# The final sum of a top-2 expert layer: three engines in five blocks, and the expert results stored token first

## The chip, the cores and the metric

The kernel runs on one core of one Trainium2 chip. The metric is device time in microseconds (us), the median of repeated runs. One further execution was recorded by the hardware profiler; its views are what the text reads.

## The reference

The kernel computes one layer for 16 batches of 128 tokens with 128 features, all in float32: a cross attention with two softmaxes, and a feed-forward layer with eight experts, of which each token uses two.

```python
x = x + xattn(layernorm(x), ctx, ctx, ...)          # 16 heads of 8
xf = layernorm(x).reshape(-1, 128)                  # 2048 tokens
probs = softmax(xf @ gate_w)                        # 8 experts
vals, idx = top_k(probs, 2); vals = vals / sum(vals)
out = 0
for e in range(8):
    out = out + combine[:, e:e+1] * (silu(xf @ w1s[e]) @ w2s[e])
x = x + out
```

The change concerns the last line: for each token the residual `y`, plus the first expert's result times one share, plus the second expert's result times the other share.

## The kernel before

The attention runs over the 16 batches in a software pipeline. Each token's normalised row is then scattered twice into the DRAM array `slots`, sorted by expert, together with the number of the row in which its result is wanted (`home`). The expert layer works through 39 tiles of 128 such rows: load the tile and the expert's `w1`, transpose, two matmul stages with a silu between, copy the result to `ys`, and scatter the 128 rows of `ys` into the DRAM array `results` (`give_back`, line 558, on POOL's queue). `results` has 2 x 2048 rows of 128 floats; row `c * 2048 + b * 128 + s` holds the result of choice `c` for token `s` of batch `b`. Twelve `ys` buffers let the scatters lag.

The order of the end, by engine:

- SyncE (SP) waits for all scatters (line 422), then issues eight loads (line 425): for each of four blocks of four batches, choice 0 into `x_sb` and choice 1 into `ctx_sb` (both free by then, together named `got`). A block's two loads count on one semaphore, `got_loaded[n]`. Then, block by block, SP waits for `added` and issues the store of four batches of `y_sb` to the output (line 429).
- ScalarE (ACT), after one small exponential for the shares, waits for a block's loads and multiplies each batch of choice 1 by its share in place (line 1023), counting `weighed`.
- VectorE (DVE) computes the shares (`gc`, lines 1478 to 1482), waits for a block's loads, and for each batch adds choice 0 times its share to `y_sb` (line 1488, a scalar_tensor_tensor). Then it waits for ACT's four activations and adds choice 1 for the whole block (line 1492).
- POOL (GpSimd) has nothing to do after its last scatter.

All tokens of a batch lie in the 128 partitions; a batch is 128 columns.

Of the kernel before, what the change touches and what calls it, by code (L numbers as in the profile page):

```python
# [27 lines left out]
ALU = mybir.AluOpType  # L28
ACT = mybir.ActivationFunctionType
AX = mybir.AxisListType  # L30

B, S, D = 16, 128, 128
# [10 lines left out]
T = 128  # L43
TOP = 2
N_TOK = B * S
BLK = 512
NBLK = N_TOK // BLK
TPB = BLK // 128
REGION = N_TOK + T
N_TILE = (TOP * N_TOK + E * (T - 1)) // T  # L50
N_SPARE = N_TILE - TOP * N_TOK // T
# [24 lines left out]
def constants():  # L76

    ident = np.eye(128, dtype=np.float32)
    heads = (np.arange(128)[:, None] // HD == np.arange(H)[None, :]).astype(np.float32)
    basis = np.zeros((HD, HD), np.float64)  # L80
    for k in range(1, HD):
        basis[k - 1, :k] = 1.0
        basis[k - 1, k] = -k
        basis[k - 1] /= np.sqrt(k * (k + 1.0))
    helmert = np.kron(np.eye(H), basis.T).astype(np.float32)
    order = np.tile(np.arange(E, 0, -1, dtype=np.float32), (128, B))
    parts = {
        "ident": ident, "heads": heads, "helmert": helmert,
        "helmert_q": helmert.reshape(128, G, Q, HD).transpose(0, 2, 1, 3).reshape(128, 128),
        "order": order,  # L90
        "behind": -1.0 * (np.arange(128)[:, None] >= np.arange(128)[None, :]),
        "region": np.tile(np.arange(E) * REGION, (128, B)),
        "home": (np.arange(TOP * N_TOK) - TOP * N_TOK).reshape(TOP * B, S).T,
        "full": np.tile(np.arange(B) * T, E)[None, :],
        "upto": np.tril(np.ones((E, E))).reshape(1, E * E),
        "tile_no": np.repeat(np.arange(N_LAST), E)[None, :]}
    return {name: np.ascontiguousarray(np.concatenate([np.asarray(parts[p], np.float32) for p in names], axis=1))
            for name, names in PACKS.items()}
# [8 lines left out]
def build(nc, x, ctx, wq1, wk1, wq2, wk2, wv, wo, gain, gate_w, w1s, w2s,  # L107
          c_weights, c_routing, c_tiles,
          slots, results, out):
    with ExitStack() as stack:  # L110
        def sb(name, shape, dt=F32):
            return stack.enter_context(nc.sbuf_tensor(name, shape, dt))
# [4 lines left out]
        def sem(name):  # L117
            return stack.enter_context(nc.semaphore(name))
# [6 lines left out]
        y_sb = sb("y_sb", [128, B, D])  # L125
# [9 lines left out]
        def columns(tile, *widths):  # L135
            starts = np.cumsum((0, *widths)).tolist()
            return [tile[:, a:b] for a, b in zip(starts, starts[1:])]

        ident, heads, helmert, helmert_q = columns(weights_c, 128, H, 128, 128)
        order, behind, region, home = columns(routing_c, B * E, 128, B * E, TOP * B)  # L140
# [3 lines left out]
        home = home.rearrange("p (t b) -> p t b", b=B)  # L144
# [42 lines left out]
        gc = sb("gc", [128, 8, B])  # L187
# [27 lines left out]
        got = [x_sb, ctx_sb]  # L215
# [63 lines left out]
        shares = sem("shares")  # L279
# [22 lines left out]
        returned = [sem(f"returned{u}") for u in range(YS)]  # L302
        got_loaded = [sem(f"got_loaded{n}") for n in range(NBLK)]
        weighed = sem("weighed")
        added = sem("added")
        stored = sem("stored")

        NLOAD = 5
# [6 lines left out]
        def _(sp):  # L315
# [104 lines left out]

            for u in range(YS):
                sp.wait_ge(returned[u], 16 * len(range(u, N_TILE, YS)))
            for n in range(NBLK):
                for c in range(TOP):
                    sp.dma_start(got[c][:, TPB * n:TPB * n + TPB, :],
                                 results[c * N_TOK + BLK * n:c * N_TOK + BLK * n + BLK, :].rearrange("(b s) d -> s b d", s=S)).then_inc(got_loaded[n], 16)
            for n in range(NBLK):
                sp.wait_ge(added, (TPB + 1) * (n + 1))
                sp.dma_start(out[TPB * n:TPB * n + TPB, :, :].rearrange("b s d -> s b d"), y_sb[:, TPB * n:TPB * n + TPB, :]).then_inc(stored, 16)
            sp.wait_ge(stored, 16 * NBLK)  # L430

        @block.gpsimd
        def _(pool):
# [119 lines left out]
            def give_back(j):  # L553

                u = j % YS
                pool.wait_ge(dest_kept, j + 1)
                pool.wait_ge(ys_kept, j + 1)
                nc.gpsimd.indirect_dma_start(results, bass.IndirectOffsetOnAxis(dest[u][:, :], 0), ys[u][:, :], None,  # L558
                                             bounds_check=last_result, oob_is_err=False).then_inc(returned[u], 16)
# [3 lines left out]
            dispatch(3, 0, TOP * COLS)  # L563
            for j in range(4, N_TILE):
                give_back(j)

        @block.tensor
        def _(pe):
# [298 lines left out]
        def _(act):  # L867
# [149 lines left out]
            act.wait_ge(margins, 1)  # L1017
            nc.scalar.activation(gc[:, 5, :], gc[:, 4, :], ACT.Exp).then_inc(shares, 1)
            act.wait_ge(shares, 2)
            for n in range(NBLK):  # L1020
                act.wait_ge(got_loaded[n], 16 * TOP)
                for b in range(TPB * n, TPB * n + TPB):
                    nc.scalar.activation(got[1][:, b, :], got[1][:, b, :], ACT.Copy, scale=gc[:, 7, b:b + 1]).then_inc(weighed, 1)

        @block.vector
        def _(dve):
# [454 lines left out]
            settled()  # L1481
            nc.vector.tensor_tensor(gc[:, 7, :], gc[:, 5, :], gc[:, 6, :], ALU.mult).then_inc(shares, 1)

            for n in range(NBLK):
                here = slice(TPB * n, TPB * n + TPB)
                dve.wait_ge(got_loaded[n], 16 * TOP)
                for b in range(TPB * n, TPB * n + TPB):
                    nc.vector.scalar_tensor_tensor(out=y_sb[:, b, :], in0=got[0][:, b, :], scalar=gc[:, 6, b:b + 1],
                                                   in1=y_sb[:, b, :], op0=ALU.mult, op1=ALU.add).then_inc(added, 1)
                dve.wait_ge(weighed, TPB * (n + 1))  # L1490
                dve.wait_ge(added, (TPB + 1) * n + TPB)
                nc.vector.tensor_tensor(y_sb[:, here, :], y_sb[:, here, :], got[1][:, here, :], ALU.add).then_inc(added, 1)


# [23 lines left out]
```

## Time and profile before

| | us |
|---|---|
| median of 3 timed runs (320.01 to 320.23) | 320.15 |
| the profiled execution, its own time | 316.99 |
| span of the profiled execution, first to last instruction | 315.0 |

In the views, PE is TensorE, DVE VectorE, ACT ScalarE, POOL GpSimd, SPq the queue of SyncE. Starts are microseconds from the span's start. "L425" is line 425. `out<-in` names tiles. "x4" counts the instructions of a merged line; its time runs from the first one's start to the last one's end, unless the view says otherwise. Text in brackets is the idle time ahead of the instruction and what ended it.

### The profile page before, as it was taken

How to read it: one execution, taken by the hardware profiler on the slowest of the kernel's cores; microseconds unless marked ns; L12 is line 12 of the kernel's file. 1: busy time of each engine (PE TensorE's matmuls, PEld its weight loads, DVE VectorE, ACT ScalarE, POOL GpSimd, SP SyncE). 2: the span in 40 equal slices, each digit the busy share in tenths (PEclk: the TensorE clock that was granted, in tenths of full speed). 3: DMA queues.
4: the chain of work that ended last, by engine and by line, in shares of the span. 5: the costliest groups of instructions: out<-in, count | busy, mean ns of one | idle time of the engine just before them, and what ended most of it. 6: DMA issues, size and time to landing. Idle time of an engine off the chain costs nothing.

```text
span 315.0 us, 6891 instructions
## 1 busy us (share of the span) xinstructions
PE 261.0 (83%) x2020; PEld 207.8 (66%) x2020; DVE 191.3 (61%) x580; ACT 169.7 (54%) x399; POOL 130.2 (41%) x246
## 2 busy tenths in 40 slices
PE   0586799999999899999999887679998899999600
PEld 0464666776677567767776654359997899999500
DVE  6258858787887898868987979516720211111236
ACT  2223458776786686777776855543333333333324
POOL 5321204324331432475543546602477764444400
PEclk9999799999999999999999999958999999999955
DMA  4991011101110111111201210523767886675076
GB/s 107 297 286 33 2 37 36 37 16 24 37 34 3 39 33 29 27 47 44 63 10 37 53 37 27 178 75 101 184 181 201 237 233 183 180 200 147 9 217 182
DMA packets 40789, 30.75 MB, mean 98 GB/s; under 512 B 5157, under 2 KB 34603, under 8 KB 40754
## 3 DMA queue, kind: packets, MB, share of 16 engines
q1 hardware_dynamic: 38482, 26.11, 32.6%
q0 software_dynamic: 2272, 4.22, 3.8%
q8 instruction: 17, 0.28, 0.4%
q14 instruction: 18, 0.15, 0.2%
HBM read 19.60 MB, written 6.71 MB: 84 GB/s over the span
## 4 chain that ended last, share of the span: by engine, by line
PE 56%; DVE 11%; DMA 10%; issue 5%; SPq 5%; ACT 3%; POOL 3%; POOLq 0%; DVEq 0%
PE p_mix L815 11%; PE p_max L619 7%; PE p_v L643 6%; DVE nmax L1077 6%; PE p_b L826 5%; PE p_mix L632 5%; PE p_v L826 5%; DMA k_p<-k_t 4%; PE p_x L588 3%; SPq L349 2%; PE p_b L661 2%; POOL slots L515 2%; PE p_k L595 2%; DMA ctx_sb<-results 2%; PE p_max L798 1%
## 5 line engine op out<-in xcount | busy, mean ns | idle before, releaser
L1077 DVE TENSOR_REDUCE nmax<-p_max 128x4 f32<-128x512 f32 x128 | 85.1, 681 | 7.4 <-PE p_max L619 6.3
L909 ACT ACTIVATE prob<-p_mix 128x512 f32<-128x512 f32 x128 | 73.4, 595 | 19.1 <-PE p_mix L632 17.6
L632 PE MATMUL p_mix<-u_t,k_p 128*128 128x256 f32 x256 | 56.4, 311 | 2.1 <-DMA u_t<-nmax_t 1.9
L619 PE MATMUL p_max<-k_p,u_t 128*128 128x512 f32 x128 | 54.1, 447 | 3.9 <-DMA k_p<-k_t 2.2
L999 ACT ACTIVATE hid_t<-p_mix 128x512 f32<-128x512 f32 x39 | 23.3, 597 | 51.5 <-PE p_mix L815 51.5
L558 POOL DMA_INDIRECT results<-ys,dest x39 | 38.3, 983 | 28.9 <-DVE dest L1420 21.6
L632 PEld LDWEIGHTS p_mix<-u_t,k_p 128*128 128x128 f32 x256 | 42.0, 192 | 12.5 <-ACT prob L909 7.6
L815 PE MATMUL p_mix<-xs_t,w 128*128 128x128 f32 x312 | 45.5, 291 | 0.7 <-issue 0.7
L815 PEld LDWEIGHTS p_mix<-xs_t,w 128*128 128x128 f32 x312 | 39.4, 198 | 3.1 <-issue 1.1
L515 POOL DMA_INDIRECT slots<-rows_x,slot x32 | 31.9, 998 | 9.6 <-issue 7.6
L643 PE MATMUL p_v<-prob,v_pad 128*32 128x256 f32 x512 | 34.5, 385 | 0.0
L619 PEld LDWEIGHTS p_max<-k_p,u_t 128*128 128x128 f32 x128 | 23.7, 195 | 8.5 <-DVE nmax L1077 3.2
L472 POOL TENSOR_TENSOR u_x<-u_x,zero 128x256 fp32r<-128x256 f32 x16 | 9.8, 613 | 40.2 <-DVE u_x L1062 40.2
L478 POOL TENSOR_TENSOR od<-o 128x112 f32<-128x112 f32 x14 | 5.9, 423 | 46.7 <-DVE o L1094 46.7
L826 PE MATMUL p_v<-w_all,hid_t 128*128 x160 | 21.4, 277 | 0.0
L643 PEld LDWEIGHTS p_v<-prob,v_pad 128*32 128x32 f32 x512 | 13.2, 109 | 12.1 <-issue 6.0
L826 PE MATMUL p_b<-w_all,hid_t 128*128 x152 | 20.3, 276 | 0.0
L826 PEld LDWEIGHTS p_v<-w_all,hid_t 128*128 128x128 f32 x160 | 19.7, 194 | 0.2
L1427 DVE COPY ys<-p_b 128x128 f32<-128x128 f32 x19 | 5.5, 291 | 23.2 <-PE p_b L826 23.2
L1062 DVE CAST u_x<-p_x 128x256 fp32r<-128x256 f32 x16 | 6.8, 423 | 20.0 <-PE p_x L589 20.0
L826 PEld LDWEIGHTS p_b<-w_all,hid_t 128*128 128x128 f32 x152 | 18.5, 192 | 0.2
L1427 DVE COPY ys<-p_v 128x128 f32<-128x128 f32 x20 | 5.8, 290 | 20.9 <-PE p_v L826 20.9
(192 smaller groups left out, 430.5 us busy)
## 6 DMA issues: line engine op xcount, KB each, us to landing
w<-in_L_ffn_w1s_dram SPq DMA_DIRECT2D x39, 256.0 KB, 3.3
k_p<-k_t SPq DMA_DIRECT2D x64, 64.0 KB, 2.1
xs<-slots SPq DMA_DIRECT2D x39, 64.5 KB
w_all<-in_L_ffn_w2s_dram SPq DMA_DIRECT2D x8, 256.0 KB, 5.3
x_sb<-results SPq DMA_DIRECT2D x4, 256.0 KB, 4.6
ctx_sb<-results SPq DMA_DIRECT2D x4, 256.0 KB, 5.1
out_dram<-y_sb SPq DMA_DIRECT2D x4, 256.0 KB, 2.4
x_sb<-in_x_dram SPq DMA_DIRECT2D x1, 768.0 KB
```

Of the source, the lines that this page charges most:

```text
L472: nc.gpsimd.tensor_tensor(rows[:, :, HD:2 * HD], rows[:, :, 0:HD].bitcast(F32), zero[:, :].unsqueeze(2).broadcast_to([128, NT * H, HD]), A ...
L515: nc.gpsimd.indirect_dma_start(slots, bass.IndirectOffsetOnAxis(slot[:, c, b:b + 1], 0), rows_x[:, c, b, :], None).then_inc(done, 16)
L558: nc.gpsimd.indirect_dma_start(results, bass.IndirectOffsetOnAxis(dest[u][:, :], 0), ys[u][:, :], None, bounds_check=last_result, oob_is_e ...
L619: nc.tensor.matmul(p_max[k % 2][:, :], u_t[u][:, g, t, :], k_p[u][:, g, :, :].rearrange("p q s -> p (q s)"), start=True, stop=True).then_i ...
L632: m = nc.tensor.matmul(p_mix[h % 2][:, 256 * k:256 * k + 256], k_p[u][:, h // 2, HALF * (h % 2) + k, :], u_t[u][:, h // 2, :, :].rearrange ...
L643: m = nc.tensor.matmul(p_v[R * q:R * q + R, 0:256], v_pad[u][:, q, R * g:R * g + R], prob[:, g, q, :], start=(g == 0), stop=(g == G - 1))
L815: m = nc.tensor.matmul(p_mix[u][:, T * c:T * c + T], w1[w][:, 128 * c:128 * c + 128], xs_t[u][:, :], start=True, stop=True)
L826: m = nc.tensor.matmul(p_y[:, 0:D], hid_t[u][:, c, :], w2_all[:, bass.ds(e, 1), c, :].rearrange("p e d -> p (e d)"), start=(c == 0), stop= ...
L909: nc.scalar.activation(prob[:, h // 2, HALF * (h % 2):HALF * (h % 2) + HALF, :].rearrange("p k n -> p (k n)"), p_mix[h % 2][:, :], ACT.Exp ...
L999: nc.scalar.activation(hid_t[u][:, :, :].rearrange("p c s -> p (c s)"), p_mix[u][:, :], ACT.Silu).then_inc(silu_done, 1)
L1077: nc.vector.tensor_reduce(nmax[:, :, k % G, k // G], p_max[k % 2][:, :].rearrange("p (n s) -> p n s", s=S), AX.X, ALU.max, negate=True).th ...
L1427: nc.vector.tensor_copy(ys[u][:, :], (p_v, p_b)[j % 2][:, 0:D]).then_inc(ys_kept, 1)
```

## The change

The batches are cut into blocks of 3, 4, 4, 3 and 2. In each block POOL takes the first batch: ACT multiplies that batch of both choices by their shares, and POOL makes two plain adds. DVE does the other batches as it did. `home` is rearranged so that row `c * 2048 + s * 16 + b` of `results` holds batch `b` of token `s`, and the loads read it so.

```diff
-BLK = 512
-NBLK = N_TOK // BLK
-TPB = BLK // 128
+BLOCKS = ((0, 3), (3, 7), (7, 11), (11, 14), (14, 16))
+NBLK = len(BLOCKS)
...
-        "home": (np.arange(TOP * N_TOK) - TOP * N_TOK).reshape(TOP * B, S).T,
+        "home": (np.arange(TOP * N_TOK) - TOP * N_TOK).reshape(TOP, S, B).transpose(1, 0, 2).reshape(S, TOP * B),
...
-            for n in range(NBLK):
+            for n, (b0, b1) in enumerate(BLOCKS):
                 for c in range(TOP):
-                    sp.dma_start(got[c][:, TPB * n:TPB * n + TPB, :],
-                                 results[c * N_TOK + BLK * n:c * N_TOK + BLK * n + BLK, :].rearrange("(b s) d -> s b d", s=S)).then_inc(got_loaded[n], 16)
-            for n in range(NBLK):
-                sp.wait_ge(added, (TPB + 1) * (n + 1))
-                sp.dma_start(out[TPB * n:TPB * n + TPB, :, :].rearrange("b s d -> s b d"), y_sb[:, TPB * n:TPB * n + TPB, :]).then_inc(stored, 16)
+                    sp.dma_start(got[c][:, b0:b1, :],
+                                 results[c * N_TOK:c * N_TOK + N_TOK, :].rearrange("(s b) d -> s b d", b=B)[:, b0:b1, :]).then_inc(got_loaded[n], 16)
+            for n, (b0, b1) in enumerate(BLOCKS):
+                sp.wait_ge(added, b1)
+                sp.wait_ge(added_pool, 2 * (n + 1))
+                sp.dma_start(out[b0:b1, :, :].rearrange("b s d -> s b d"), y_sb[:, b0:b1, :]).then_inc(stored, 16)
...
+            pool.wait_ge(shares, 2)
+            for n, (b0, b1) in enumerate(BLOCKS):
+                pool.wait_ge(weighed, b1 + n + 1)
+                nc.gpsimd.tensor_tensor(y_sb[:, b0, :], y_sb[:, b0, :], got[0][:, b0, :], ALU.add).then_inc(added_pool, 1)
+                pool.wait_ge(added_pool, 2 * n + 1)
+                nc.gpsimd.tensor_tensor(y_sb[:, b0, :], y_sb[:, b0, :], got[1][:, b0, :], ALU.add).then_inc(added_pool, 1)
...
-            for n in range(NBLK):
+            for n, (b0, b1) in enumerate(BLOCKS):
                 act.wait_ge(got_loaded[n], 16 * TOP)
-                for b in range(TPB * n, TPB * n + TPB):
+                for b in range(b0, b1):
                     nc.scalar.activation(got[1][:, b, :], got[1][:, b, :], ACT.Copy, scale=gc[:, 7, b:b + 1]).then_inc(weighed, 1)
+                nc.scalar.activation(got[0][:, b0, :], got[0][:, b0, :], ACT.Copy, scale=gc[:, 6, b0:b0 + 1]).then_inc(weighed, 1)
...
-                here = slice(TPB * n, TPB * n + TPB)
+                here = slice(b0 + 1, b1)
                 dve.wait_ge(got_loaded[n], 16 * TOP)
-                for b in range(TPB * n, TPB * n + TPB):
+                for b in range(b0 + 1, b1):
                     nc.vector.scalar_tensor_tensor(out=y_sb[:, b, :], in0=got[0][:, b, :], scalar=gc[:, 6, b:b + 1],
                                                    in1=y_sb[:, b, :], op0=ALU.mult, op1=ALU.add).then_inc(added, 1)
-                dve.wait_ge(weighed, TPB * (n + 1))
-                dve.wait_ge(added, (TPB + 1) * n + TPB)
+                dve.wait_ge(weighed, b1 + n)
+                dve.wait_ge(added, b1 - 1)
                 nc.vector.tensor_tensor(y_sb[:, here, :], y_sb[:, here, :], got[1][:, here, :], ALU.add).then_inc(added, 1)
```

## Rows read from the trace of the kernel before

**Rows 1.** The page, part 4: the chain that ended last, by engine

```profile
PE 56%; DVE 11%; DMA 10%; issue 5%; SPq 5%; ACT 3%; POOL 3%; POOLq 0%; DVEq 0%
```

**Rows 2.** The same chain in order of time, its end: start, us, what

```profile
297.55 2.09 DMA results<-ys,dest
...
301.29 5.24 DMA ctx_sb<-results
...
308.56 1.06 DVE y_sb L1488 x4
```

**Rows 3.** Timeline of 285 to 316 us: start, us, instruction, idle before

```profile
299.76 0.39 SPq L425 DMA_DIRECT2D x_sb<-results  x1
...
303.43 1.38 SPq L425 DMA_DIRECT2D x_sb<-results  x1
304.07 1.14 DVE L1488 SCALAR_TENSOR_TENSOR y_sb<-x_sb,gc,y_sb 128x128 f32<-128x128 f32 x4 [6.92 <-DMA ctx_sb<-results]
304.13 1.28 ACT L1023 ACTIVATE ctx_sb<-ctx_sb,gc 128x128 f32<-128x128 f32 x4 [7.69 <-DMA ctx_sb<-results]
...
309.82 1.28 ACT L1023 ACTIVATE ctx_sb<-ctx_sb,gc 128x128 f32<-128x128 f32 x4 [0.20 <-DMA ctx_sb<-results]
...
311.56 0.69 DVE L1492 TENSOR_TENSOR y_sb<-y_sb,ctx_sb 128x512 f32<-128x512 f32 x1
```

**Rows 4.** The stores (line 429), and the issue of the last alone

```profile
L429 SPq DMA_DIRECT2D out_dram<-y_sb x4: 372/378/383, 306.2 to 312.3; - x4
...
out_dram<-y_sb SPq DMA_DIRECT2D x1, 256.0 KB, 2.3
```

**Rows 5.** Windows of 1 us: us, DVE busy (count), PEclk, DMA share, GB/s

```profile
301.00:302.00 1.00, 0.00 (x0) 0.50 0.71 213
...
305.00:306.00 1.00, 0.77 (x2) 0.50 1.09 323
306.00:307.00 1.00, 0.57 (x3) 0.50 1.17 308
```

**Rows 6.** DMA of 198 to 201.2 (rate in 40 slices), then of 304 to 310

```profile
GB/s 179 205 179 230 307 333 333 230 256 154 230 307 282 282 463 333 282 282 205 231 256 307 359 360 334 231 410 384 333 410 410 410 384 410 410 410 410 462 384 359
DMA packets 548, 1.02 MB, mean 318 GB/s; under 512 B 72, under 2 KB 72, under 8 KB 548
...
q1 hardware_dynamic: 509, 0.93, 85.4%
q0 software_dynamic: 39, 0.09, 6.9%
...
DMA packets 3500, 1.74 MB, mean 290 GB/s; under 512 B 104, under 2 KB 3500, under 8 KB 3500
```

**Rows 7.** Issues of `w1` loads (ns min/median/max), and a load of 64 KB to its landing

```profile
L374 SPq DMA_DIRECT2D w<-in_L_ffn_w1s_dram x35: 332/333/1124, 210.6 to 286.3; - x35
...
wo_sb<-in_L_xattn_wo_dram SPq DMA_DIRECT2D x1, 64.0 KB, 1.9
```

**Rows 8.** Lines of ACT and DVE: ns min/median/max, first and last start

```profile
L1023 ACT ACTIVATE ctx_sb<-ctx_sb,gc x16: 384/386/402, 304.1 to 310.7; 128x128 f32<-128x128 f32 x16
...
L1488 DVE SCALAR_TENSOR_TENSOR y_sb<-x_sb,gc,y_sb x16: 344/346/352, 304.1 to 311.1; 128x128 f32<-128x128 f32 x16
...
L1142 DVE TENSOR_TENSOR y_sb<-p_b,x_sb x16: 272/292/293, 57.6 to 213.1; 128x128 f32<-128x128 f32 x16
```

**Rows 9.** Lines of POOL: ns min/median/max, first and last start

```profile
L464 POOL TENSOR_TENSOR ctx_x<-ctx_b,ctx_x x16: 449/459/465, 9.4 to 168.1; 128x128 fp32r<-128x128 f32 x16
...
L478 POOL TENSOR_TENSOR od<-o x14: 417/423/427, 51.0 to 189.0; 128x112 f32<-128x112 f32 x14
```

**Rows 10.** Timeline: line 1223 alone, and beside POOL

```profile
107.47 0.18 DVE L1223 SCALAR_TENSOR_TENSOR g<-g,gl 128x32 f32<-128x32 f32 x1
...
149.81 0.59 DVE L1223 SCALAR_TENSOR_TENSOR g<-g,gl 128x32 f32<-128x32 f32 x1
149.90 0.39 POOL L485 TENSOR_TENSOR on<-od,orstd 128x112 f32<-128x112 f32 x1
```

More of the change, by code:

```diff
@@ L305, in build @@
         added = sem("added")
+        added_pool = sem("added_pool")
         stored = sem("stored")
@@ L1482, in _ @@
             nc.vector.tensor_tensor(gc[:, 7, :], gc[:, 5, :], gc[:, 6, :], ALU.mult).then_inc(shares, 1)
-            for n in range(NBLK):
-                here = slice(TPB * n, TPB * n + TPB)
+            for n, (b0, b1) in enumerate(BLOCKS):
+                here = slice(b0 + 1, b1)
                 dve.wait_ge(got_loaded[n], 16 * TOP)
-                for b in range(TPB * n, TPB * n + TPB):
+                for b in range(b0 + 1, b1):
                     nc.vector.scalar_tensor_tensor(out=y_sb[:, b, :], in0=got[0][:, b, :], scalar=gc[:, 6, b:b + 1],
                                                    in1=y_sb[:, b, :], op0=ALU.mult, op1=ALU.add).then_inc(added, 1)
-                dve.wait_ge(weighed, TPB * (n + 1))
-                dve.wait_ge(added, (TPB + 1) * n + TPB)
+                dve.wait_ge(weighed, b1 + n)
+                dve.wait_ge(added, b1 - 1)
                 nc.vector.tensor_tensor(y_sb[:, here, :], y_sb[:, here, :], got[1][:, here, :], ALU.add).then_inc(added, 1)
```

## The prediction

> **What bounds the kernel now.** I read the profile from the outside in. The summary of the chain that ended last comes first, because it says how much of the run the change can reach: TensorE holds 56% of it, the waits for transfers 10% and DVE 11% [rows 1]. The change touches neither TensorE nor anything ahead of the last scatter, except the row numbers that the scatters use.
>
> Next I read the same chain in order of time at its end [rows 2]. The last scatter lands, the queue of SyncE (SP) starts to issue loads at 299.76, a load issued at 301.29 lands 5.24 us later, and from then on ScalarE (ACT) and after it VectorE (DVE) carry the chain. Four multiply-adds of DVE are on it from 308.56, so at the end it is DVE that is late. The timeline gives each piece its place [rows 3]: ACT starts its first block at 304.13 and its last at 309.82, each time released by a landing, and is idle before it. DVE's last add starts at 311.56 and ends at 312.25, so 2.43 us after the last landing. The fourth store is issued at 312.3 and lands 2.3 us later [rows 4]: 314.6, against the span's 315.0. So two things set the end: the pace of the loads up to 306.5, then DVE's 1.83 us a block (1.14 for four multiply-adds, 0.69 for the add).
>
> Third, the pace. From 301 on the transfers are never far from full, with a busy share of 0.71 to 1.17 and 213 to 323 GB/s [rows 5]. From the first block's landing to the last's, 5.7 us, three blocks of 0.524 MB came in, which is 276 GB/s. From the first issue to the first landing, 4.3 us, such a block's bytes take 1.9; 2.4 is issue, start and completion.
>
> **The change, part by part.** The profiled execution took 316.99 us (span 315.0); the median of the timed runs is 320.15. The 3.2 us between them lie outside these stages, so I work out a difference inside the span and take it off 320.15.
>
> *Layout.* `home` only names other rows. The 39 scatters keep their count; they write rows 8 KB apart times the token's distance instead of 512 B. For the last scatter I keep its 2.09 us [rows 2].
>
> *Loads.* A partition's share of a block was four runs of 512 B; it becomes one run of 1 to 2 KB, if the transfer is built from the longest run common to both sides, as the other loads with 2 KB rows are. How fast longer runs go is not seen in this stage. The nearest rows are the loads of `w1` (2 KB rows; no packet there lies between 512 B and 2 KB): 318 GB/s at a share of 0.854 + 0.069, so 345 at full share, and mostly 410 in the last quarter of that stretch, against 290 at a share above one in the tail [rows 6]. I take 375, between 345 and 410, because the tail keeps the queue full as that last quarter does. Bounds: 276 (no gain) and 410; below 276 is a rival. Ten loads are issued instead of eight; a 2 KB-row load takes 0.33 us of SP [rows 7] against 0.39 to 1.38 now [rows 3], so issue stays ahead of the bytes.
>
> Landings, with 2.4 us ahead of the first: block 0 (0.393 MB) 299.76 + 2.40 + 1.05 = 303.2; block 1 (0.524 MB, 1.40) 304.6; block 2 306.0; block 3 (1.05, and 0.52 for the first store's 0.197 MB, which cuts in) 307.6; block 4 (0.262 MB, 0.70) 308.3. Now it is 309.82.
>
> *ACT.* Four activations take 1.28 us and one 0.386 [rows 3, 8], so 0.298 apart. It gains five, one a block, and each sits ahead of the next block's activations. (k + 1) x 0.298 + 0.09 gives 1.28, 1.58, 1.58, 1.28, 0.98, the overhead dropping out when blocks adjoin: ends at 304.5, 306.2, 307.7, 308.9, 309.8. ACT, now idle half the tail, becomes nearly continuous.
>
> *DVE.* It loses five of sixteen multiply-adds and a batch from each add. A multiply-add is 0.265 from the next ((1.14 - 0.346)/3) [rows 3, 8]. The add of 512 columns takes 0.69 [rows 3] and a DVE add of 128 columns 0.29, 1.04 ns a column [rows 8], so 0.43, 0.56, 0.56, 0.43, 0.29. In all 11 x 0.265 + 2.27 = 5.2 us against 7.3 now (4 x 1.83).
>
> *POOL.* Idle in the tail until now, it gets ten adds of 128 x 128 from two tensors. Nearest rows: 0.459 (128 columns, two tensors, written in runs of eight) and 0.423 (112 columns) [rows 9]. I take 0.455, bounds 0.42 and 0.46. Two and the wait between: 0.96 a block. Each waits for the last activation of its block. Behind a waiting POOL there is only POOL's next add; SP's stores wait for both engines in order. Alone, the last pair would run from 309.85 to 310.8.
>
> *POOL beside DVE.* This is the step that I could most easily have costed at nothing. A DVE multiply-add with two inputs in SBUF took 0.18 us alone; the same line took 0.59 where a POOL operation of 0.39 ran beside it [rows 10]. DVE stood until POOL was done. All eleven multiply-adds and five adds of DVE read two SBUF tensors, as do POOL's ten. From 308.95, where POOL may start on block 3, what must go one after the other is POOL's four adds (1.82), and DVE's add of block 3, multiply-add of block 4 and add of block 4 (0.43 + 0.27 + 0.29): 2.8 us, to 311.75. Without any exclusion it is 310.8. If everything from the first block on excluded everything, 303.2 + 5.2 + 4.55 = 312.95. I take 311.75, as the row shows the whole wait.
> The Trainium skill's page "SBUF — State Buffer", section "Who interferes with whom", says that a VectorE instruction with two SBUF inputs and a GpSimd one that reads SBUF contend for a shared read port and that the later one is blocked until the first finishes. The stretched multiply-add agrees; by that rule taken to its end the last store would be issued at 312.95.
>
> *Last store.* It is 128 KB instead of 256. 0.131 MB less at about 300 GB/s is 0.43 us, so 1.9 instead of 2.3; a load of 64 KB at the start took 1.9 [rows 4, 7]. Bounds 1.8 and 2.3. It is the fifth store, but the fourth is issued about 1 us earlier and its 0.197 MB are through by then.
>
> **Sum.** Last store issued 311.75 instead of 312.3: 0.55. Its landing: 0.4. Together about 0.95 us earlier, 319.2.
>
> **Rivals.**
> *The port takes it all* (no change). POOL's pair for a block comes just when DVE adds the block before or starts the next, and a backlog grows from block 0 on: last store at 312.95, landing 1.9 later, 314.85, against 314.6: 320.4. For it: the full stretch [rows 10]. Against: DVE has gaps (0.4 us a block at least, waiting for ACT) in which POOL can run.
> *The loads are no quicker* (no change). Either the runs are still moved as 512 B, or `results` gives no more than now. At 276 GB/s the last block lands at 309.8 as now, ACT ends at about 311.1 and POOL at 312.1 to 312.6; with 1.9, 314.0 to 314.5: 319.6 to 320.1. For it: the tail's 290 is measured at a full share, and the `w1` stretch has slices of 154 to 282 too [rows 6].
> *The strided rows are slower* (slower). Each token's run now lies 8 KB behind the last, where each batch was one stretch of 64 KB, and the scatters write with the same pitch. No transfer in the trace reads such a pitch. The nearest low rate is 213 GB/s, the loads' first second [rows 5]: the last block lands at 299.76 + 2.4 + 2.29/0.213 = 312.9, plus 0.98 (ACT), 0.98 (POOL), 1.9: 316.8, 2.2 us later, 322.4. It decides once the rate is below 250 GB/s: 0.64 us later means a store at 313.3, and so a landing at 311.35.
> The Trainium skill's page "DMA: Bandwidth & Descriptors", section "Latency and other measured facts", lists rates that fall with HBM row pitches of large powers of two, 2 MiB and up. No run here shows any such pitch.
> *More than forecast.* 410 GB/s and little exclusion: last store at 310.7, 2.0 us gained, 318.2.
>
> **How the numbers follow.** This kernel's runs (320.01 to 320.23) and a comparison of them can tell about 0.2%, 0.64 us, from no change. Forecast 0.46 (own range 318.7 to 319.8; a part of 0.08 lies within 0.2%); more than forecast 0.08; port 0.16; loads no quicker 0.16 (of both, 0.04 gain over 0.64 us); strided rows 0.14. So faster 0.50, same 0.36, slower 0.14. The range leaves out most of the slow case and half of the very fast one: 318.2 to 320.8.
>
> **What would show it.** Packets of 1 to 2 KB in the tail and a busy tail above 330 GB/s; the last load landed before 309; ACT with 21 activations and hardly a gap from the first landing; DVE's multiply-adds well over 0.35 where POOL runs, and POOL's adds over 0.455 where DVE came first; the last store issued before 312 and landing in 1.9. The forecast is wrong if the loads land no earlier, if either DVE or POOL is still two adds behind when ACT has finished, or if the scatters land later than 2.1 us.

## The result, and the profile after

The kernel became slower: a median of 324.5 us against 320.12 us of the kernel before in the same comparison, 20 runs each, a ratio of 1.0108 [1.0072, 1.0143], which is 3.5 us [2.3, 4.6]. The ratio, here and below, leaves out executions more than 1.5% above the fastest of their kernel, the profiled one of after (325.98) among them; the two medians alone would make it 4.4 us. The prediction was 319.2 in a range of 318.2 to 320.8: time and sign are both wrong.

The profiled execution of after took 325.98 us with a span of 324.0, against 316.99 and 315.0 before. Of these 9 us the change made less than half. Single executions of one kernel lie 6 to 7 us apart (before: 317.52 to 323.53; after: 320.43 to 327.6), so where the first load is issued says little: at 299.76 before, at 304.83 after, and between 302.9 and 306.2 in the profiles of the twelve experiments. One of those is the old program up to that point, and has 303.56. What can be compared is what comes behind that issue, and the tails below are counted from it.

The end of the new span, in windows (us, length, then busy time and count of PE, PEld, DVE, ACT and POOL, the clock, DMA share, GB/s):

```profile
314.00:316.00 2.00, 0.00 (x0) 0.00 (x0) 1.55 (x3) 2.00 (x9) 1.12 (x3) 0.50 0.53 160
316.00:318.00 2.00, 0.00 (x0) 0.00 (x0) 1.41 (x3) 0.67 (x3) 1.75 (x4) 0.50 0.50 143
318.00:320.00 2.00, 0.00 (x0) 0.00 (x0) 0.00 (x0) 0.00 (x0) 0.00 (x0) 0.50 0.52 152
320.00:324.00 4.00, 0.00 (x0) 0.00 (x0) 0.00 (x0) 0.00 (x0) 0.00 (x0) 0.50 0.00 0
```

From 320 to 324 no engine computes and no byte moves. The last store is through, and yet the program goes on for 4 us. The waits of SP's queue in this stretch (line and what it waited for: us in all, times, longest) name an end of a wait that cannot be it:

```profile
SPq L109 <- PEq L109: 4.0, 1, 4.0
SPq L109 <- DMA out_dram<-y_sb: 1.4, 1, 1.4
```

Before, the same two rows, there at line 110, were:

```profile
SPq L110 <- DMA out_dram<-y_sb: 1.9, 1, 1.9
SPq L110 <- PEq L110: 0.2, 1, 0.2
```

Line 109 (110 before) is the program's block, at whose end all engines meet. Each engine has a DRAIN there and then waits for the others. The rows of that line show when (ns min/median/max, first and last start):

```profile
L109 POOLq EVENT_SEMAPHORE  x2: 17/17/17, 323.8 to 323.9; - x2
L109 PEldq DRAIN  x1: 807/807/807, 300.5 to 300.5; - x1
...
L109 DVEq DRAIN  x1: 368/368/368, 317.2 to 317.2; - x1
L109 POOLq DRAIN  x1: 6380/6380/6380, 317.4 to 317.4; - x1
...
L109 SPq DRAIN  x1: 7/7/7, 320.0 to 320.0; - x1
L109 SPq EVENT_SEMAPHORE  x1: 17/17/17, 324.0 to 324.0; - x1
```

TensorE, which the wait names, was through at 301.3, DVE at 317.5, SP at 320.0. POOL's DRAIN stands from 317.42 to 323.80; POOL's own semaphore rows follow at 323.8, SP's at 324.0, so everything waits for it. Its row opens while POOL's last add still runs (317.45 to 317.90, below), so 5.9 us of it are the drain's own. The kernel before has the same drain in another place:

```profile
L110 POOLq DRAIN  x1: 7332/7332/7332, 297.1 to 297.1; - x1
```

Its row opens just ahead of POOL's last scatter (297.55) and is over at 304.4, 5.87 us after that instruction's end at 298.53. The span ran to 315.0, so it cost nothing. The change gave POOL work up to the very end, and so put this drain behind the end.

The rest of the tail, the timeline of after (start, us, instruction, idle before), with the lines that answer to [rows 3]:

```profile
304.83 0.33 SPq L425 DMA_DIRECT2D x_sb<-results  x1
...
308.57 0.61 DVE L1497 SCALAR_TENSOR_TENSOR y_sb<-x_sb,gc,y_sb 128x128 f32<-128x128 f32 x2 [6.33 <-DMA ctx_sb<-results]
308.63 0.98 ACT L1031 ACTIVATE ctx_sb<-ctx_sb,gc 128x128 f32<-128x128 f32 x3 [7.09 <-DMA ctx_sb<-results]
309.01 0.43 SPq L425 DMA_DIRECT2D ctx_sb<-results  x1
...
313.05 1.28 ACT L1031 ACTIVATE ctx_sb<-ctx_sb,gc 128x128 f32<-128x128 f32 x4 [1.21 <-DMA ctx_sb<-results]
...
315.70 0.68 ACT L1031 ACTIVATE ctx_sb<-ctx_sb,gc 128x128 f32<-128x128 f32 x2
...
316.53 0.54 DVE L1497 SCALAR_TENSOR_TENSOR y_sb<-x_sb,gc,y_sb 128x128 f32<-128x128 f32 x1
316.88 0.50 POOL L571 TENSOR_TENSOR y_sb<-y_sb,x_sb 128x128 f32<-128x128 f32 x1
317.17 0.36 DVE L1501 TENSOR_TENSOR y_sb<-y_sb,ctx_sb 128x128 f32<-128x128 f32 x1
317.45 0.45 POOL L573 TENSOR_TENSOR y_sb<-y_sb,ctx_sb 128x128 f32<-128x128 f32 x1
```

The last load and the last store, by their issues (KB, us from issue to landing), the second answering to [rows 4]:

```profile
ctx_sb<-results SPq DMA_DIRECT2D x1, 128.0 KB, 5.7
...
out_dram<-y_sb SPq DMA_DIRECT2D x1, 128.0 KB, 1.8
```

The last load, issued at 309.01, lands 9.84 us after the first issue. Before, the last landed 10.04 after it, at 309.80, where ACT could start its last block [rows 3]. POOL's last add ends at 317.90 and the last store is issued at 317.98, 13.15 us after the first load; before it was 12.52. It lands in 1.8 instead of 2.3. So even without the drain the new tail is no shorter: SP is done with its wait for the last store at 14.97 instead of 14.82. The span ends 4.23 us behind that point, where it was 0.40 before: the drain adds 3.8 us.

### The profile page after: what moved, and what is told of

Its sections match the earlier page's. It is cut to its first block, busy times and chain, and to the rows that moved or that the text cites. A ratio compares the mean times of both kernels' runs of the same rounds, so it can differ in the third digit from the quotient of the medians.

```text
span 324.0 us, 6912 instructions
## 1 busy us (share of the span) xinstructions
PE 262.9 (81%) x2020; PEld 209.2 (65%) x2020; DVE 190.8 (59%) x576; ACT 171.1 (53%) x404; POOL 134.2 (41%) x256
## 4 chain that ended last, share of the span: by engine, by line
PE 57%; DMA 11%; DVE 9%; issue 5%; SPq 4%; ACT 4%; POOL 3%; POOLq 0%; ACTq 0%
PE p_mix L823 12%; PE p_max L627 7%; PE p_v L651 6%; DVE nmax L1086 6%; PE p_b L834 5%; PE p_v L834 5%; DMA k_p<-k_t 5%; PE p_mix L640 4%; PE p_x L596 3%; SPq L349 3%; PE p_b L669 2%; POOL slots L516 2%; PE p_k L603 2%; DMA ctx_sb<-results 2%; PE p_max L806 1%
## 5 line engine op out<-in xcount | busy, mean ns | idle before, releaser
L823 PEld LDWEIGHTS p_mix<-xs_t,w 128*128 128x128 f32 x312 | 40.2, 202 | 3.1 <-issue 1.2
L834 PE MATMUL p_b<-w_all,hid_t 128*128 x152 | 21.2, 284 | 0.0
L834 PEld LDWEIGHTS p_b<-w_all,hid_t 128*128 128x128 f32 x152 | 19.3, 199 | 0.3
```

What stands on the lines that cost most here:

```text
L823: m = nc.tensor.matmul(p_mix[u][:, T * c:T * c + T], w1[w][:, 128 * c:128 * c + 128], xs_t[u][:, :], start=True, stop=True)
L834: m = nc.tensor.matmul(p_y[:, 0:D], hid_t[u][:, c, :], w2_all[:, bass.ds(e, 1), c, :].rearrange("p e d -> p (e d)"), start=(c == 0), stop= ...
```

## The experiments

Two questions had to be told apart: whether POOL's drain is the loss, and what the new layout and the split of the sum are worth without it. The times are ratios to the kernel before with their 95% interval. The table behind the experiments has the tail of each.

**e1, the drain alone.** The kernel before, with one tiny POOL instruction (a fill of nine columns that nothing reads any more) behind DVE's last add:

```diff
                 give_back(j)
 
+            pool.wait_ge(added, (TPB + 1) * NBLK)
+            nc.gpsimd.memset(t_used[:, :], 0.0)
```

> The kernel before, with one tiny POOL memset (one partition, 9 numbers) behind DVE's last add; nothing else is changed. Theory 'closing drain': POOL's closing drain ends some 5.9 us after POOL's last instruction whatever that is, so it now ends near 318.3 on the scale of the profile before, where the last store has landed at 314.6: 3.4 to 3.7 us slower, ratio about 1.011, and the drain row starts beside the memset and lasts 5.9 us or more. Rivals 'layout' (rows of results 8 KB apart slow the scatters and the loads) and 'port' (POOL's adds hold up DVE): no layout and no POOL add is in this kernel, so no change, ratio 1.000.

Measured: 1.008 [1.0032, 1.0128]. Its POOL instruction and its drain:

```profile
315.55 0.10 POOL L568 MEMSET t_used<- 1x9 f32 x1 [13.22 <-DVE y_sb L1495]
```

```profile
L110 POOLq DRAIN  x1: 5988/5988/5988, 315.5 to 315.5; - x1
```

An instruction of 0.1 us that ends at 315.65 moves the drain's end to 321.52, 5.87 us behind it, and the span's end 3.9 us behind SP's wait, instead of 0.4. So the drain's length does not depend on what POOL did last, and late POOL work alone costs about what the change lost (1.008 and 1.0108, in intervals that overlap). Up to SP's wait this kernel is the kernel before, and yet SP is done at 14.26 and not at 14.82: half a microsecond between two tails says nothing.

**e2, no POOL in the sum.** After, with POOL's loop taken out and its two adds a block done by DVE, behind DVE's own add:

```diff
-            pool.wait_ge(shares, 2)
-            for n, (b0, b1) in enumerate(BLOCKS):
...
                 nc.vector.tensor_tensor(y_sb[:, here, :], y_sb[:, here, :], got[1][:, here, :], ALU.add).then_inc(added, 1)
+                dve.wait_ge(weighed, b1 + n + 1)
+                nc.vector.tensor_tensor(y_sb[:, b0, :], y_sb[:, b0, :], got[0][:, b0, :], ALU.add).then_inc(added_pool, 1)
+                dve.wait_ge(added_pool, 2 * n + 1)
+                nc.vector.tensor_tensor(y_sb[:, b0, :], y_sb[:, b0, :], got[1][:, b0, :], ALU.add).then_inc(added_pool, 1)
```

> The changed kernel with POOL's ten adds made by DVE behind its own adds of the block; layout, blocks and ACT's 21 activations stay. Closing drain: POOL ends with its last scatter, the drain is hidden again and 3.8 us come back; DVE has 10 adds of 0.29 us more, so the last store is issued about where it is in the changed kernel or up to 1 us later: ratio to the kernel before 1.000 to 1.005. Layout: the 3.5 us stay, ratio 1.011 or more. Port: what DVE lost beside POOL comes back, under 1 us, ratio 1.008 to 1.011.

Measured: 1.0064 [1.0036, 1.0093]. The exposed drain is gone from the tail (it is over long before the end), and SP is done at 15.25. The time lies above the 1.000 to 1.005 that was expected if the drain were all: it is still above that of the kernel before, and this run alone does not say why.

**e3, POOL stops early.** After, with POOL's share only in blocks 0 and 1; in blocks 2 to 4 DVE does all batches, as it did before:

```diff
+ON_POOL = 2
...
-            for n, (b0, b1) in enumerate(BLOCKS):
+            for n, (b0, b1) in enumerate(BLOCKS[:ON_POOL]):
                 pool.wait_ge(weighed, b1 + n + 1)
...
-                nc.scalar.activation(got[0][:, b0, :], got[0][:, b0, :], ACT.Copy, scale=gc[:, 6, b0:b0 + 1]).then_inc(weighed, 1)
+                if n < ON_POOL:
+                    nc.scalar.activation(got[0][:, b0, :], got[0][:, b0, :], ACT.Copy, scale=gc[:, 6, b0:b0 + 1]).then_inc(weighed, 1)
...
-                here = slice(b0 + 1, b1)
+                first = b0 + (n < ON_POOL)
+                here = slice(first, b1)
```

> The changed kernel with POOL taking its batch in the first two blocks only; in the last three DVE takes all batches and ACT has no extra activation. Closing drain: POOL's last add ends some 8 us after the first load's issue and the drain 6 us later, 14 us, before the last store lands (15 us): the whole 3.8 us come back, ratio 0.998 to 1.003. Layout: ratio stays at 1.011. Port: at most the last three blocks' share comes back, ratio 1.008 to 1.010.

Measured: 1.0001 [0.9962, 1.0041]. POOL's last add and its drain:

```profile
312.11 0.45 POOL L574 TENSOR_TENSOR y_sb<-y_sb,ctx_sb 128x128 f32<-128x128 f32 x1
```

```profile
L110 POOLq DRAIN  x1: 6378/6378/6378, 312.1 to 312.1; - x1
```

The same drain of 6.38 us runs from 312.08 to 318.46 here and ends 1.0 us ahead of the span (319.45). That is the whole loss taken back, with the layout and the blocks of the change kept. The edit also spares ACT three activations and POOL six adds, so it is e1 that shows the drain by itself.

**e4, the drain paid early.** After, with a drain of POOL written out right behind its last scatter, where POOL would wait anyway, and POOL's ten adds kept:

```diff
                 give_back(j)
 
+            pool.drain()
             pool.wait_ge(shares, 2)
```

> The changed kernel with a drain instruction of POOL's own ahead of its wait for the shares, just behind the last scatter, where POOL has nothing to do for over 5 us. If the 5.9 us are a flush of what the scatters left behind, it is paid there, hidden behind the loads, and the closing drain is short: the 3.8 us come back, ratio 0.999 to 1.002. If every closing drain costs 5.9 us whatever ran before it, the ratio stays at 1.011 and both drains show some 6 us. Layout and port: ratio stays at 1.011 and neither drain matters.

Measured: 1.0097 [1.0053, 1.0142], though the drain is hidden:

```profile
L109 POOLq DRAIN  x1: 557/557/557, 318.5 to 318.5; - x1
L568 POOLq DRAIN  x1: 7312/7312/7312, 302.5 to 302.5; - x1
```

The early drain takes the long time (7.31 us, with the last scatter's issue in its row), and the closing one is short: its row of 0.557 holds POOL's last add (318.49 to 318.95), and it ends within 0.1 us of it. So the long drain is paid once, by the first one behind the scatters. But the time did not follow. This execution's loads were late, 7.38 to the landing of the second block and 10.45 to the last, and its store was issued at 13.99. The theory that the drain is all of the loss was at odds with e2 and e4, and the next runs took the layout as the suspect.

**f1, the layout alone.** Before, with the new `home` and the loads by token, in the old four blocks of four batches:

```diff
-        "home": (np.arange(TOP * N_TOK) - TOP * N_TOK).reshape(TOP * B, S).T,
+        "home": (np.arange(TOP * N_TOK) - TOP * N_TOK).reshape(TOP, S, B).transpose(1, 0, 2).reshape(S, TOP * B),
...
-  results[c * N_TOK + BLK * n:c * N_TOK + BLK * n + BLK, :].rearrange("(b s) d -> s b d", s=S)
+  results[c * N_TOK:c * N_TOK + N_TOK, :].rearrange("(s b) d -> s b d", b=B)[:, TPB * n:TPB * n + TPB, :]
```

> The kernel before with the token-first layout alone: home and the loads changed, four blocks of four, no POOL work. The profiles so far have 83.8 and 84.3 us from the first silu to the last in kernels with the old layout and 86.5 to 86.8 in four with the new one. Theory 'the layout costs in the expert stage' (scattering rows 8 KB apart slows what runs beside the scatters): that stretch takes 86.5 us or more here too, and the kernel is 2 to 3 us slower, ratio 1.006 to 1.009; the last load lands 9.4 to 10 us after the first issue as with the old layout. Theory 'the drain is all' (the stretch differs by chance, or by POOL's later work): about 84, ratio 1.000. The forecast's theory (quicker loads): the last landing 1.5 us earlier, ratio 0.997.

Measured: 0.9998 [0.9956, 1.0041], last landing at 9.69 against 10.04. The layout neither costs nor gives anything that this can tell.

**f2, another pitch.** e3 with 17 rows a token instead of 16, so that tokens lie 8.5 KB apart instead of 8 (one row of each token stays unused):

```diff
+PITCH = 17
+N_RES = TOP * S * PITCH
...
+        "home": (np.arange(N_RES) - N_RES).reshape(TOP, S, PITCH)[:, :, :B].transpose(1, 0, 2).reshape(S, TOP * B),
...
+  results[c * S * PITCH:c * S * PITCH + S * PITCH, :].rearrange("(s b) d -> s b d", b=PITCH)[:, b0:b1, :]
```

> POOL's batch in the first two blocks only, token-first layout, but with 17 rows from token to token instead of 16 (one row of each 17 stays unused), so 8704 B instead of 8192. Theory 'power-of-two pitch': the expert stage falls back to about 84 us from the first silu to the last and the loads become quicker than 9.8 us, ratio to the kernel before 0.992 to 0.998. Theory 'distance' (rows far apart are slow whatever the pitch): 86.5 us and 9.8 us stay, as in the same kernel with 16, ratio 1.000 to 1.005. Theory 'the drain is all': no difference to the kernel with 16.

Measured: 0.9982 [0.9948, 1.0017]. The last block landed 8.68 us after the first issue, the earliest up to then, and SP was done at 13.74. The time is just short of the 0.992 to 0.998 that was expected if the pitch mattered, and the interval still holds 1.

**f3 and f4, the old layout under the new split.** e3 and e4 with `home` and the loads' rows as before (the edit of f1 taken back in each, the runs by batch now in the blocks of the change):

```diff
-  results[c * N_TOK:c * N_TOK + N_TOK, :].rearrange("(s b) d -> s b d", b=B)[:, b0:b1, :]
+  results[c * N_TOK + S * b0:c * N_TOK + S * b1, :].rearrange("(b s) d -> s b d", s=S)
```

> Blocks of 3, 4, 4, 3 and 2, POOL's batch in the first two only, and the old layout (batch first) with its 512 B rows. Layout theory: the expert stage takes about 84 us, 2.5 us less than in the same kernel with the new layout, and the tail is as there or 0.4 us shorter: ratio to the kernel before 0.996 to 1.000. Theory 'the drain is all': same as the same kernel with the new layout.

> All five blocks with POOL's batch, a drain of POOL's own behind its last scatter, old layout. Layout theory and closing-drain theory together: the expert stage about 84 us, the closing drain under 1 us, ratio 0.996 to 1.000, and 2.5 us below the same kernel with the new layout. If the early drain itself slows the loads beside it (in its first run the second block landed at 7.4 us instead of 5.3), the second block lands late here too and the ratio is 1.000 to 1.004. If the layout is without effect the ratio is 1.0097 as with the new layout.

Measured: 0.9987 [0.9947, 1.0027] and 1.0011 [0.9972, 1.0051]. f3 is e3's time again, so with POOL out of the way the layout makes no difference there that the times can tell. f4 is below e4, by a step that the two intervals hardly part. Its second block landed at 5.86, with the same early drain.

**g1, a drain ahead of the scatters.** After, with the extra drain at POOL's start, behind its early adds and ahead of its first scatter:

```diff
             split_keys(0)
             split_keys(1)
+            pool.drain()
             pool.wait_ge(loaded, 16 * NLOAD)
```

> The changed kernel with a drain of POOL's own at the start of the attention, ahead of its first scatter. If the 5.9 us are what the scatters leave behind, this drain is short (under 1 us) and the closing one still lasts 5.9 us after POOL's last add: ratio to the kernel before 1.008 to 1.013 as for the changed kernel. If they are a cost of the first drain in a program, whatever ran before, this one takes some 6 us at a place where PE has to wait for POOL, the closing one is under 1 us, and the ratio is anywhere from 1.000 to 1.015.

Measured: 1.0205 [1.013, 1.028], from only four executions of this kernel; 1.008 to 1.013 was expected. Both drains:

```profile
L109 POOLq DRAIN  x1: 6380/6380/6380, 317.3 to 317.3; - x1
...
L491 POOLq DRAIN  x1: 914/914/914, 15.1 to 15.1; - x1
```

Ahead of the scatters a drain is short: 0.914 in its row, and over within 0.1 us of the add ahead of it (15.51 to 15.91). The closing drain is as long as in after, 6.38. So it is neither the end of a program nor the first drain in it that is long, but the first drain behind the scatters: fills, copies, casts and adds stand ahead of the short one too, and the scatters are the one kind of work that POOL does only behind it. The amount of other POOL work between the two drains (over 150 operations) is a rival that no run rules out. Why this kernel is a further per cent above after isn't shown: its profile is after's, in the tail (end at 19.23 against 19.20) and ahead of it (first load at 304.71 against 304.83).

**g2, g3 and g4.** g2 is e4 with the pitch of f2 and g3 is f1 with it (in both the edit that f2 shows, in g3 with the old blocks); g4 is e4 once more, without any edit to it. The line that g2 and g3 share:

```diff
-        "home": (np.arange(TOP * N_TOK) - TOP * N_TOK).reshape(TOP, S, B).transpose(1, 0, 2).reshape(S, TOP * B),
+        "home": (np.arange(N_RES) - N_RES).reshape(TOP, S, PITCH)[:, :, :B].transpose(1, 0, 2).reshape(S, TOP * B),
```

> All of the change, with 17 rows from token to token and POOL's early drain. Closing-drain theory: closing drain 0.56 us, so it costs nothing beside the last store. If the 17-row pitch is what made the loads of its first run quicker (last landing 8.7 us after the first issue against 9.7 to 10.4 with 16), the last landing is at 8.5 to 9.0 again, the last store is issued 11.5 to 12.2 after the first load and the ratio is 0.994 to 0.998. If that was chance, the landing is near 9.8 and the ratio 0.999 to 1.002.

> The kernel before with the token-first layout alone, 17 rows from token to token. If the pitch matters: last landing 8.5 to 9.0 us after the first issue instead of 9.69 with 16 rows; four blocks of DVE's 1.83 us then end some 0.5 us earlier, ratio 0.996 to 0.999. If not: 9.4 to 10.0, ratio 1.000.

> The changed kernel with POOL's early drain, a second time. Its first run had the closing drain at 0.56 us and yet a ratio of 1.0097 [1.0053, 1.0142], with the second block's landing 2 us late. If the early drain slows the loads beside it, both come again: second landing over 7 us after the first issue, ratio 1.007 or more. If that was the spread of the runs: second landing near 5.4 us, ratio 0.999 to 1.004.

Measured: g2 1.0006 [0.9965, 1.0048], g3 0.9975 [0.9932, 1.0018], g4 1.0047 [0.9998, 1.0096]. With the odd pitch the last landing came at 9.13 in g2 and 9.55 in g3, both later than the 8.5 to 9.0 that was expected if the pitch mattered. g4 came out lower than e4, and its interval reaches down to no change. Its second block landed at 5.90 where e4's had taken 7.38, so the early drain is not shown to slow the loads beside it.

All tails, in us from the issue of the first load (SP done is the end of SP's wait for the last store), worked out from the timeline, the issues and the rows of the closing line of each profile:

| kernel | last landing | last store issued | SP done | end | ratio | closing drain |
|---|---|---|---|---|---|---|
| before | 10.04 | 12.52 | 14.82 | 15.22 | | hidden |
| after | 9.84 | 13.15 | 14.97 | 19.20 | 1.0108 [1.0072, 1.0143] | exposed |
| e1 | 9.40 | 11.96 | 14.26 | 18.19 | 1.0080 [1.0032, 1.0128] | exposed |
| e2 | 9.84 | 13.43 | 15.25 | 15.65 | 1.0064 [1.0036, 1.0093] | hidden |
| e3 | 9.82 | 12.65 | 14.49 | 14.89 | 1.0001 [0.9962, 1.0041] | hidden |
| e4 | 10.45 | 13.99 | 15.82 | 16.22 | 1.0097 [1.0053, 1.0142] | early |
| f1 | 9.69 | 12.27 | 14.56 | 14.96 | 0.9998 [0.9956, 1.0041] | hidden |
| f2 | 8.68 | 11.91 | 13.74 | 14.14 | 0.9982 [0.9948, 1.0017] | hidden |
| f3 | 10.07 | 13.07 | 14.90 | 15.30 | 0.9987 [0.9947, 1.0027] | hidden |
| f4 | 9.69 | 12.63 | 14.46 | 14.86 | 1.0011 [0.9972, 1.0051] | early |
| g1 | 9.90 | 13.18 | 15.02 | 19.23 | 1.0205 [1.0130, 1.0280] | exposed |
| g2 | 9.13 | 12.30 | 14.12 | 14.52 | 1.0006 [0.9965, 1.0048] | early |
| g3 | 9.55 | 12.15 | 14.46 | 14.86 | 0.9975 [0.9932, 1.0018] | hidden |
| g4 | 9.72 | 13.05 | 14.87 | 15.27 | 1.0047 [0.9998, 1.0096] | early |

The drain decides how far the end lies behind SP's wait. Where it is exposed, the end lies 3.9 to 4.2 us behind SP's wait; in all others it lies 0.4 behind. The three kernels with an exposed drain are at 1.008 to 1.02. Those with a hidden or an early one lie around 1, but for e2, e4 and g4.

What these three have in common is that all five blocks are split and the pitch is 16 rows. They stand at 1.0047 to 1.0097, 1.5 to 3.1 us, of which their tails show 0.05 to 1.0 (SP's end against 14.82). f4 and g2, with the same split but another layout or pitch, stand at 1.0011 and 1.0006. One profile a kernel, with single executions several us apart, can't say where the remainder lies. It stays open whether it is there at all, and if so, whether it is in this tail. One suspicion was followed up and fell: the stage of the experts, from its first `hid_t` to its last, was longer after than before, which looked like a price of the layout's scatters. The activations of that stage (count | busy, mean ns | idle before, and what ended it) in before, and in f3, which has the old layout:

```profile
L999 ACT ACTIVATE hid_t<-p_mix 128x512 f32<-128x512 f32 x39 | 23.3, 597 | 51.5 <-PE p_mix L815 51.5
```

```profile
L1008 ACT ACTIVATE hid_t<-p_mix 128x512 f32<-128x512 f32 x39 | 23.3, 597 | 54.0 <-PE p_mix L824 54.0
```

f3 waits 2.5 us longer there and has not a row of the new layout. From the first start of this line to the last, the stage takes 83.8 us in before, 84.3 in e1, 84.7 in f2 and 86.5 to 87.0 in the other eleven profiles. f1, f3, g2 and g3 are among the eleven and are timed like before, and before's profile is of an execution of 316.99 where its median is 320.12. So chance is the likelier reading, but no kernel was profiled with both lengths.

No kernel is shown to beat before. f2 and g3 have the lowest ratios, and both intervals hold 1.

## Why the prediction was wrong

**The step that failed** is the sentence on POOL's place in the queue: "Behind a waiting POOL there is only POOL's next add". Behind POOL's last add there was also POOL's closing drain. The account of the kernel before has the same gap, where it says that POOL has nothing to do after its last scatter. The drain stood in the trace of before, 7.33 us long, as a row of the queue's line 110 that ended at 304.4 among the loads. The prediction costed the drain of no engine, and so moved an engine's last work from 1.2 us ahead of the first load's issue to 13.1 us behind it without asking what follows that work. The runs put its price at 5.9 us behind POOL's last instruction. Of these 2.1 run beside the last store's issue and landing (317.90 to 320.0), and 3.8 are exposed. This is the mechanism of the slowdown: e1 makes it alone, e3 takes it away, and in all fourteen profiles the span's end follows SP's wait by 0.4 us where the drain is over and by 3.9 to 4.2 where it isn't. g1 against e4 points to the scatters as what calls it up. In the times one end stays open: e2, e4 and g4, also without an exposed drain, came only part of the way back, or not at all.

The rival on the slower side was another one: strided rows that load slower, 2.2 us. Its sign came true by a cause that it didn't have. Something of its mechanism was there, in a stretch of 1.5 us (below), but as a whole the loads were not slower than before (9.84 against 10.04 to the last landing), and f1 shows the layout alone at 0.9998.

**Loads.** This is the term that would have made the forecast too good even without the drain. Forecast were 375 GB/s and the last landing 8.5 us behind the first issue; it came 9.84 behind. By the measure that gave 276 GB/s before, from the first block's landing (3.72) to the last's, 1.70 MB came in during 6.12 us: 278 GB/s, next to the lower bound. So the rival "the loads are no quicker" held for the pace. The runs were longer, as the DMA line of 308 to 314 shows against that of [rows 6]:

```profile
DMA packets 1408, 1.77 MB, mean 295 GB/s; under 512 B 137, under 2 KB 940, under 8 KB 1407
```

1408 packets for 1.77 MB, against 3500 for 1.74 before, and 295 GB/s against 290. The fewer and longer packets arrived, and for a while the rate that was hoped of them did too. Two windows of after, 4.5 to 6.0 and 6.5 to 8.5 us behind the first issue (window, length, clock, DMA share, GB/s):

```profile
309.33:310.83 1.50, 0.50 0.68 187
311.33:313.33 2.00, 0.50 1.05 372
```

The first of them in before, and in f2, whose tokens lie 8.5 KB apart:

```profile
304.26:305.76 1.50, 0.50 1.08 319
```

```profile
307.38:308.88 1.50, 0.50 0.91 318
```

So the 375 that was forecast came late, at 372, and a dip to 187 ahead of it took it back. The dip is in all seven profiles with tokens 8 KB apart (after, e2, e3, e4, f1, g1 and g4: 131 to 191 GB/s in the same window) and in none of the other seven (pitch of 17: 318, 336 and 318; old layout: 315 to 319). f2 against e3, g2 against e4 and g4, and g3 against f1 differ in nothing but the pitch, so it is the pitch that makes the dip; how, no trace shows. The row that I leaned on, the `w1` loads with 410 in the last quarter of their stretch, was of another stage and another pitch.

**ACT** was to have "hardly a gap from the first landing". It waited 0.37 us for block 1 and 1.21 for block 2, and had no gap behind that. So ACT was held by the loads, as before, and then by its 21 activations: from 313.05 to its last it never stood still.

**POOL beside DVE** was forecast rightly in kind and nearly in size. The multiply-adds that met a POOL add took up to 0.61 us against 0.34 alone, and POOL's adds up to 0.534 against 0.447:

```profile
L1497 DVE SCALAR_TENSOR_TENSOR y_sb<-x_sb,gc,y_sb x11: 340/353/609, 308.6 to 316.5; 128x128 f32<-128x128 f32 x11
```

```profile
L571 POOL TENSOR_TENSOR y_sb<-y_sb,x_sb x5: 447/498/534, 310.1 to 316.9; 128x128 f32<-128x128 f32 x5
```

One pair that meets in each direction, from the timeline of after; in the first the add of DVE ahead of POOL's runs from 314.36 to 314.92:

```profile
314.70 0.53 POOL L571 TENSOR_TENSOR y_sb<-y_sb,x_sb 128x128 f32<-128x128 f32 x1 [1.71 <-ACT x_sb L1032]
```

```profile
315.31 0.61 DVE L1497 SCALAR_TENSOR_TENSOR y_sb<-x_sb,gc,y_sb 128x128 f32<-128x128 f32 x1
```

```profile
315.31 0.45 POOL L573 TENSOR_TENSOR y_sb<-y_sb,ctx_sb 128x128 f32<-128x128 f32 x1
```

From the last landing to the last store's issue the prediction had 3.45 us (308.3 to 311.75). It was 3.31, and 2.48 before. The rival "the port takes it all" did not come about: no backlog grew, as POOL still stood idle for 1.71 us ahead of block 2, waiting for ACT, and DVE's and POOL's last adds end within 0.4 us of each other. That the last store was issued 13.15 us behind the first load, next to that rival's 13.19 (312.95 less 299.76), is the work of the late loads. The price of this step is that the split made the way from the last landing to the store longer, not shorter (2.9 to 3.5 us in the six kernels with all five blocks split between POOL and DVE, 2.5 to 2.6 in the four with before's blocks), and only an early landing could have paid for it. The rule of the Trainium skill's page "SBUF — State Buffer", section "Who interferes with whom", that the prediction weighed against its rows, agrees in that one of the two waits for the other. That the later one is held is not what the starts of the rows show: at 315.31 both rows open together and DVE's ends 0.15 us behind POOL's, and in [rows 10], which the prediction counted for the rule, the stretched DVE row opens first (149.81 against 149.90).

**The last store** landed in 1.8 us; forecast were 1.9 instead of 2.3.

In sum, without the drain: the last store was issued at 13.15 where 12.0 was forecast (1.30 later by the loads, 0.14 earlier behind them), and SP was done at 14.97 where 14.82 was the old time and about 13.9 the forecast. The gain of 0.95 us was not there, the tail was 0.15 longer instead, and 3.8 us of drain came on top. That makes 4.0 in the profiles (19.20 against 15.22), and the timed runs say 3.5 [2.3, 4.6].

## What to carry to other kernels

Before an engine is given late work, look at what it does behind its last instruction: the closing rows of each engine belong to the list of things to be moved, even where they cost nothing now. An engine with an expensive ending should stop early (e3) or pay for it while it is idle, by a drain of its own ahead of the late work (e4, whose closing drain was short; in time this came back to before's only with another layout or pitch, f4 and g2, and why isn't shown). At a meeting of all engines the view of waits can name an engine that was done long ago; which one is late is read from the closing row that ends last.

## What the runs showed of the hardware

POOL's DRAIN took 5.9 us beyond POOL's last instruction in every kernel where it was the first behind the indirect scatters, whether that last instruction was a scatter (before), an add (after) or a fill of 0.1 us (e1), and though the scatters had landed 13.2 us earlier in after (at 304.7, where its last add ends at 317.9) and some 12 in e1. The next drain, or one ahead of all scatters, was over within 0.1 us. What POOL does in these 5.9 us no trace shows.

Loads of runs of 1 to 2 KB from rows 8 KB apart fell to 131 to 191 GB/s between 4.5 and 6.0 us behind their first issue in all seven profiles with that pitch, where the three with 8.5 KB moved 318 to 336. The last of five blocks landed at 8.68 and 9.13 us with 8.5 KB (f2, g2) and at 9.72 to 10.45 with 8 (after, e2, e3, e4, g1, g4), a difference of some 1 us; with four blocks it was 9.55 against 9.69 (g3, f1). The times of whole kernels (0.9982, 1.0006, and 0.9975 for g3) don't part this gain from nothing.
